# A four-image transformer layer on eight cores: the start of image 1 put in another order, with part of VectorE's and ScalarE's work given to GpSimd

## The chip, the cores and the metric

One Trainium2 chip, eight cores, each with its own part of the batch: 32 images with their texts, four of them on each core. No core talks to another. The metric is the device time of one launch in microseconds (us), that of the slowest core. Of the engines of a core, TensorE multiplies matrices into PSUM, VectorE, ScalarE and GpSimd work element by element, and SyncE issues DMAs; each runs its own list of instructions in order and waits on semaphores that the others raise.

## The reference

```python
h = tok(x)                                   # 196 patches of 768 values to 192, a first token ahead
h = concatenate([h, txt], axis=1)            # + 128 text tokens: 325 tokens of 192
h = h + attention(layernorm(h))              # 12 heads of 16, q and k normed and rotated, causal
h = h + ffn(layernorm(h))                    # one shared and three routed experts, inner 384, top 2
```

In attention, `y = softmax(q @ k.T * 0.12) @ v`, and the result is `y @ c_proj_w.T`. An expert is `silu(x @ gate) * (x @ up) @ down`. All inputs are 32-bit floats.

## The kernel before

The program is written out engine by engine; what stands in an engine's list is the order in which it runs. The 325 tokens (with one of padding, 326 columns) are held in three tiles of 128, 128 and 70. Where 32-bit accuracy is wanted, an operand is split into a high part, rounded for TensorE's faster format, and a low part, the rest; a copy makes the high part and a subtraction the low one.

The work is staged so that the attention of one image runs beside the FFN of the image before. Ahead of that is a start: images 0 to 2 are embedded, image 0 goes through its whole attention alone (`start_score`, `value`, `y_to_rows`, `divide_rows`, `y_to_cols`, `project_y`, `add_residual`, then the second norm), and q, k and v of image 1 are made beside it. Image 3 is embedded in pieces (`embed_last`). Then `turn(1)` to `turn(4)` follow. In turn i, TensorE runs twelve FFN units of image i-1 (`unit`, gate and up products of 128 inner columns, ten matmuls of 326 columns each), puts the scores of image i between them (`scores_after`), then the value matmuls of image i in three groups of four heads (`value`), the router and the down products.

In the first part of the program, y goes this way: `value` leaves y of four heads with heads along the partitions; a copy to `y_cols` (`start_keep_y`), transposes to rows of tokens (`y_to_rows`, all twelve heads together), a division by the sum of each head's exps (`divide_rows`), transposes back (`y_to_cols`), high and low part (`keep_high`, `keep_low`), the projection.

The first four of image 1's twelve scores are computed ahead of turn 1 (`early_score`, with the causal mask added on TensorE), and so is its first group of values. The FFN weights come in four pieces of three units, each split into a high part (`ffn_high` on ScalarE, or a copy on VectorE) and low parts (`split_ffn` on VectorE): piece 0 and 1 in the start, 2 and 3 in turn 1, behind the units in `SPLIT_BEHIND`; `unit` waits for the piece at units 3, 6 and 9. GpSimd issues the DMAs that double q of the first two images (`start_double_q`), computes the inverse roots of the norms (`inverse_root`, four small operations) and, in turn 1, multiplies the exps of image 1 by the causal mask (`mask_last`, `mask_full`). `keep_warm` runs matmuls whose result nobody reads.

## Time and profile before

| | us |
|---|---|
| median of three runs | 249.59 (248.94 to 249.73) |
| the profiled execution, whole | 250.64 |
| its span, first to last instruction, slowest core (core 1) | 248.8 |
| spans of the eight cores | 243.4 to 248.8 |
| busy in the span: TensorE, VectorE, ScalarE, GpSimd | 231.9, 163.8, 122.6, 60.7 |

The profile is of one execution. Lines such as L502 are lines of the program; a helper that issues all matmuls has one line, so the operands tell them apart: `probs,v_ones` is a value matmul, `qt,kt` and `qt_up,kt` a score, `const` with another operand a transpose in 32 bits, `ident_r,qk_split` a transpose of q or k, `once` an embedding, `wa_hi` alone a warm matmul, `xt,wf` an FFN unit. TensorE (PE) is busy for 93% of the span, but its list waits in the first 75 us, up to the first FFN unit, and here and there in turn 1.

### The profile page before, as it was taken

The numbers are of one execution on the slowest core, as the hardware profiler recorded it, in microseconds if no ns is written. First come the engines' busy times: TensorE is split into PE (matmuls) and PEld (weight loads), VectorE is DVE, ScalarE is ACT, GpSimd is POOL, SyncE is SP. The second block draws the span as 40 slices with busy tenths as digits, with TensorE's granted clock in tenths as the row PEclk, the third lists the DMA queues.
The fourth block names the chain that finished last, engine by engine and source line by source line (L and its number), as shares of the span: only waits on it lengthen the run. The fifth ranks groups of instructions, "written<-read, shape, count | busy, mean of one in ns | idle before, by whom it ended". The sixth has DMA issues, their size and how long they took to land.

```text
span 248.8 us, 4662 instructions; the slowest of 8 cores (243.4 to 248.8 us)
## 1 busy us (share of the span) xinstructions
PE 231.9 (93%) x1788; PEld 208.4 (84%) x1788; DVE 163.8 (66%) x452; ACT 122.6 (49%) x252; POOL 60.7 (24%) x102
## 2 busy tenths in 40 slices
PE   4897989989979989999999999999999999999994
PEld 1767979969958778998988879989888788999994
DVE  6047998936727876779984457799544566456752
ACT  2034866886556764354576862555666312132200
POOL 7020215003412750052026620620165202000000
PEclk9999998999999999999999999999999999999999
DMA  6999405002080000000123000001230000100001
GB/s 140 306 303 331 162 2 143 22 0 56 23 248 31 0 3 1 3 0 0 42 68 94 4 0 4 0 0 43 69 96 0 3 0 0 44 0 0 3 0 40
DMA packets 7542, 14.19 MB, mean 57 GB/s; under 512 B 1484, under 2 KB 5600, under 8 KB 7392
## 3 DMA queue, kind: packets, MB, share of 16 engines
q1 hardware_dynamic: 7008, 12.89, 16.8%
q0 software_dynamic: 512, 1.00, 1.7%
q8 instruction: 14, 0.23, 0.4%
q14 instruction: 8, 0.07, 0.1%
HBM read 8.89 MB, written 1.00 MB: 40 GB/s over the span
## 4 chain that ended last, share of the span: by engine, by line
PE 74%; DVE 11%; ACT 8%; issue 3%; DMA 3%; POOL 1%; POOLq 0%; DVEq 0%; ACTq 0%
PE ps L502 68%; PE ps L506 4%; DMA once<-in_first 3%; ACT wide L1015 2%; PE ps L785 1%; ACT qt_up L1006 1%; ACT qt L1006 1%; DVE o L1366 1%; DVE rms L1438 1%; DVE rms L1418 1%; ACT wf L1006 1%; DVE wf L1641 1%; ACT probs L1035 1%; DVE stats L1383 1%; POOL rstd L1265 1%
## 5 line engine op out<-in xcount | busy, mean ns | idle before, releaser
L502 PE MATMUL ps<-xt,wf 128*128 128x326 f32 (+1 forms) x480 | 81.1, 325 | 1.7 <-DVE ht L1347 0.7
L502 PEld LDWEIGHTS ps<-xt,wf 128*128 128x128 f32 (+1 forms) x480 | 68.9, 188 | 7.8 <-issue 3.8
L502 PE MATMUL ps<-w_down_s,ht 128*128 128x192 f32 (+1 forms) x288 | 50.1, 328 | 1.2 <-DVE o L1366 1.2
L502 PEld LDWEIGHTS ps<-w_down_s,ht 128*128 128x128 f32 (+1 forms) x288 | 44.2, 174 | 4.0 <-DVE o L1366 1.9
L1340 DVE SCALAR_TENSOR_TENSOR once<-once,ps 128x326 f32<-128x326 f32 x48 | 23.6, 492 | 30.6 <-ACT once L1023 30.4
L1035 ACT ACTIVATE probs<-ps 128x792 f32<-128x792 f32 (+1 forms) x48 | 31.5, 668 | 19.6 <-PE ps L502 19.2
L1023 ACT ACTIVATE once<-ps 128x326 f32<-128x326 f32 x48 | 21.3, 443 | 26.1 <-PE ps L502 25.9
L1347 DVE TENSOR_TENSOR ht<-once,ps 128x326 f32<-128x326 f32 x48 | 23.8, 495 | 1.6
L1257 POOL TENSOR_TENSOR probs<-probs,const 128x512 f32<-128x512 f32 x16 | 19.4, 1211 | 11.4 <-ACT probs L1035 11.4
L1015 ACT ACTIVATE wide<-h,rstd 128x192 f32<-128x192 f32 (+1 forms) x30 | 14.5, 521 | 11.5 <-POOL rstd L1269 11.5
L1366 DVE SCALAR_TENSOR_TENSOR o<-ps,route,o 128x192 f32<-128x192 f32 (+1 forms) x36 | 13.1, 408 | 7.2 <-PE ps L502 7.2
L502 PE MATMUL ps<-qt,kt 128*128 128x198 f32 (+4 forms) x72 | 17.0, 272 | 0.6 <-ACT probs L1035 0.5
L1263 POOL TENSOR_TENSOR rstd<-mean_var,power 128x3 f32<-128x3 f32 x8 | 1.6, 194 | 61.9 <-DVE mean_var L1388 61.9
L502 PE MATMUL ps<-qt_up,kt 128*128 128x198 f32 (+4 forms) x72 | 16.5, 264 | 0.0
L502 PE MATMUL ps<-probs,v_ones 128*32 128x326 f32 (+2 forms) x288 | 14.2, 334 | 0.7 <-ACT probs L1035 0.7
L502 PE MATMUL ps<-wa_hi,xt 128*128 128x288 f32 (+1 forms) x48 | 14.7, 319 | 0.1
L502 PE MATMUL ps<-once 128*128 128x192 f32 (+1 forms) x48 | 11.5, 398 | 2.5 <-DMA once<-in_first 2.5
L502 PEld LDWEIGHTS ps<-probs,v_ones 128*32 128x32 f32 (+1 forms) x288 | 8.2, 110 | 5.7 <-ACT probs L1035 0.8
L1250 POOL TENSOR_TENSOR probs<-probs,const 69x140 f32<-69x140 f32 x16 | 8.1, 505 | 20.3 <-ACT probs L1035 20.2
L502 PEld LDWEIGHTS ps<-qt,kt 128*128 128x128 f32 (+3 forms) x72 | 11.7, 171 | 1.4 <-ACT probs L1035 1.1
L502 PEld LDWEIGHTS ps<-once 128*128 128x128 f32 (+1 forms) x48 | 9.2, 208 | 4.0 <-issue 3.2
L502 PEld LDWEIGHTS ps<-qt_up,kt 128*128 128x128 f32 (+3 forms) x72 | 11.7, 172 | 0.1
(129 smaller groups left out, 370.5 us busy)
## 6 DMA issues: line engine op xcount, KB each, us to landing
ht<-in_w_ffn SPq DMA_DIRECT2D x2, 768.0 KB, 10.6
raw_apart<-in_w_ffn SPq DMA_DIRECT2D x2, 768.0 KB, 14.2
kt<-kt SPq DMA_DIRECT2D x16, 81.5 KB, 2.0
probs<-in_x_cols SPq DMA_DIRECT2D x2, 591.0 KB, 9.3
once<-in_first SPq DMA_DIRECT2D x2, 583.5 KB, 7.1
w_down_s<-in_w_down SPq DMA_DIRECT2D x1, 1152.0 KB, 7.7
probs<-in_w_rows SPq DMA_DIRECT2D x1, 772.0 KB, 8.1
out<-o SPq DMA_DIRECT2D x4, 192.0 KB
```

The lines of the kernel that those rows point to most:

```text
L502: return nc.tensor.matmul(dst, lhs, rhs, start=first, stop=last)
L506: return nc.tensor.transpose(dst, src, ident[0:n, 0:n])
L785: return nc.tensor.transpose(ps[:, bank, tile_cols(t)].bitcast(F32R), x, ident_r[0:c, 0:c])
L1006: return nc.scalar.activation(dst, src, ACT.Copy)
L1015: return nc.scalar.activation(dst, src, ACT.Identity, bias=coef[:, 3, t:t + 1], scale=coef[:, 0, t:t + 1])
L1023: nc.scalar.activation(tanh_g[:, k % 2, :], ps[:, GATE[k % 3], 0:COLS], ACT.Tanh, scale=0.5).then_inc(tanh_done.sem, 1)
L1035: nc.scalar.activation(dst, src, ACT.Exp, scale=ATTN_SCALE / ROOT_GAIN ** 2).then_inc(exp_done.sem, 1)
L1250: nc.gpsimd.tensor_tensor(d, d, shaped(causal[0:REAL2], [[0, 2], [1, COLS2]]), ALU.mult).then_inc(masked.sem, 1)
L1257: nc.gpsimd.tensor_tensor(d, d, shaped(causal[:], [[0, 2], [0, 2], [1, P]]), ALU.mult).then_inc(masked.sem, 1)
L1340: v.scalar_tensor_tensor(out=gated[:, k % 2, :], in0=tanh_g[:, k % 2, :], scalar=1.0, in1=ps[:, GATE[k % 3], 0:COLS], op0=ALU.add, op1=ALU ...
L1347: v.tensor_tensor(ht[:, k, :], gated[:, k % 2, :], ps[:, UP[k % 3], 0:COLS], ALU.mult).then_inc(h_ready.sem, 1)
L1366: last = v.scalar_tensor_tensor(out=o[0:c, t, :], in0=d, scalar=route[0:c, 6, t, e - 1:e], in1=o[0:c, t, :], op0=ALU.mult, op1=ALU.add)
```

## The change

It touches the start, from the loads up to turn 1, and through the places of scores and splits turn 1 itself.

- Warm matmuls: four load steps instead of three; 7 instead of 8 behind the embedding of image 2; 3 new ones ahead of the first turn of q and k of image 0; 2 instead of 6 ahead of the first score; 5 and 2 in place of 4, 4 and 4 ahead of turn 1.
- y of image 0: the copy of the second group of y is VectorE's. The last group's value matmuls run in the order of tiles 0, 2, 1, and only tile 1 waits for the last exp. The first eight heads are turned to rows, divided and (their 128 columns) turned back ahead of the last four heads. The turns of q and k of image 1 and the pieces of image 3's embedding are put behind that, in eight pieces instead of four.
- Image 1: two early scores instead of four, and their exps behind the copies of the second norm. The values of its first group are computed in turn 1.
- GpSimd: it copies V of image 1 (ScalarE before), and makes the low parts of the FFN pieces 1 and 2 (VectorE before). The high part of piece 2 is ScalarE's as before, behind unit 1 instead of unit 2. Piece 3 stays where it was.

```diff
-LOAD_STEPS, WARM_STEPS = 3, [8, 6, 4, 4]
+LOAD_STEPS, WARM_STEPS = 4, [7, 2, 3, 5, 2]
 HIDE = -2.0 ** 17
-SPLIT_BEHIND = {2: 2, 4: 3}
+SPLIT_BEHIND = {1: 2, 4: 3}
+POOL_SPLITS = (1, 2)
...
-EARLY_SCORES, EARLY_BANK, EARLY_VALUE_BANK = 4, [0, 6], 4
+EARLY_SCORES, EARLY_BANK = 2, [4, 6]
...
+START_ROWS_BANK, LAST_ROWS_BANK, START_PROJ_BANK = 2, 6, 2
...
+START_VALUE_BANK, VALUE_BEHIND = [6, 7, 6], {7: 0, 10: 1}
+DVE_KEEPS_Y = (1,)
+FIRST_HEADS = P // HEAD_DIM
...
+            def last_start_value():
+
+                pe.wait_ge(exp_done.sem, exp_done.at(0, 2 * PAIRS - 1))
+                pe.wait_ge(y_kept.sem, y_kept.at(0, 1))
+                start_value_tile(0, True, False)
+                start_value_tile(2, False, False)
+                start_rows((0, 1))
+                pe.wait_ge(exp_done.sem, exp_done.at(0, 2 * PAIRS))
+                start_value_tile(1, False, True).then_inc(value_done.sem, 1)
+
+
+            def start_value_tile(t, first, last):
+
+                k, at = REAL2 if t == 2 else P, [0, P_MID, P_LAST][t]
+                for j in range(GROUP):
+                    head, at_head = GROUP * 2 + j, GROUP * 2 + 2 * (j % 2) + j // 2
+                    done = mm(ps[SLOT * j:SLOT * j + SLOT, START_VALUE_BANK[2], TILE_AT[t]:COLS],
+                              v_ones[0:k, head // 6, t, head % 6, :], probs[0:k, at_head, at:at + COLS - TILE_AT[t]],
+                              first, last)
+                return done
+
+
+            def start_rows(groups):
+
+                pe.wait_ge(y_kept.sem, y_kept.at(0, groups[-1] + 1))
+                for t in range(TILES):
+                    n = TILE_COLS[t]
+                    for g in groups:
+                        bank, at = (LAST_ROWS_BANK, t * P) if g == GROUPS - 1 else (START_ROWS_BANK + t, g * P)
+                        last = turned(ps[0:n, bank, at:at + P], y_cols[:, g, tile_cols(t)], P)
+                last.then_inc(y_turned.sem if groups[-1] == GROUPS - 1 else s_first_rows, 1)
...
+            keep_warm(2, QKV_BANK[2])
...
-            value(2, 0, False, START_VALUE_BANK[2])
-            y_to_rows(0)
-            first_groups(1, START_KEEP_BANK[1])
+            last_start_value()
+            start_rows((2,))
+            pe.wait_ge(s_first_divided, 1)
+            turn_wide(0, y_wide(0), START_YT_BANK, yt_turned)
             pe.wait_ge(s_x[3], 16)
             embed_last(0)
-            y_to_cols(0, False, START_YT_BANK)
+            pe.wait_ge(y_ready.sem, y_ready.at(0, 1))
+            turn_wide(1, y_wide(0), START_YT_BANK, yt_turned)
+            embed_last(1)
+            first_groups(1, START_KEEP_BANK[1])
+            project_y(0, False, START_PROJ_BANK)
             for n in range(2, 4):
                 start_qk_turn(n, 1)
-            embed_last(1)
-            keep_warm(2, WARM_BANK[1])
-            project_y(0, False)
-            early_score(0)
-            embed_last(2)
-            early_score(1)
+            for part in range(2, 6):
+                embed_last(part)
             for n in range(4, 2 * GROUPS):
                 start_qk_turn(n, 1)
-            embed_last(3)
-            early_score(2)
-            keep_warm(3, WARM_BANK[1])
-            early_score(3)
-            keep_warm(3, WARM_BANK[1])
-            pe.wait_ge(exp_done.sem, exp_done.at(1, EARLY_SCORES - 1))
+            embed_last(6)
+            embed_last(7)
+            early_score(0)
+            keep_warm(3, START_YT_BANK + 1)
             norm2_turn(0)
-            pe.wait_ge(qt_kept.sem, qt_kept.at(1, GROUPS))
-            pe.wait_ge(kt_kept.sem, kt_kept.at(1, GROUPS))
-            value(0, 1, False, EARLY_VALUE_BANK)
+            early_score(1)
+            keep_warm(4, START_PROJ_BANK)
...
-            for n in range(2 * PAIRS):
+            for n in range(2 * PAIRS - 1):
                 exp(n, 0, START_SCORE_BANK[n])
-                if n in VALUE_BEHIND:
+                if n in VALUE_BEHIND and VALUE_BEHIND[n] not in DVE_KEEPS_Y:
                     start_keep_y(VALUE_BEHIND[n])
             start_qk_high(0, 1)
+            exp(2 * PAIRS - 1, 0, START_SCORE_BANK[2 * PAIRS - 1])
             start_qk_high(1, 1)
+            start_qk_high(2, 1)
             start_keep_y(2)
-            start_qk_high(2, 1)
-            act.wait_ge(s_v1, TILES)
-            for a in range(2):
-                copy(v_ones[:, a, :, :, 0:HEAD_DIM],
-                     o[:, :, a * HALF_V:(a + 1) * HALF_V].rearrange("p t (h d) -> p t h d", d=HEAD_DIM)).then_inc(v_kept.sem, a + 1)
-            start_keep_q(0, 1)
             for h in range(2):
                 keep_high(h, yt[:, 2 * h, :], START_YT_BANK + h, yt_turned, 0, yt_hi)
-            start_keep_q(1, 1)
-            for n in range(2):
-                exp(n, 1, EARLY_BANK[n % 2])
-            start_keep_q(2, 1)
-            for n in range(2, EARLY_SCORES):
-                exp(n, 1, EARLY_BANK[n % 2])
+            for g in range(GROUPS):
+                start_keep_q(g, 1)
             act.wait_ge(n2_ready.sem, n2_ready.at(0, 1))
             norm2(0)
             keep_n2_high(0)
-            keep_y(0, 1, EARLY_VALUE_BANK)
+            for n in range(EARLY_SCORES):
+                exp(n, 1, EARLY_BANK[n % 2])
...
+            def pool_split_ffn(j):
+
+                w, raw_w, n = split_units(j), raw_part(j), POOL_SPLITS.index(j)
+                pool.wait_ge(s_ffn_high, j + 1)
+                if n:
+                    pool.wait_ge(s_ffn_split[POOL_SPLITS[n - 1]], 1)
+                nc.gpsimd.tensor_tensor(w[:, :, 1], raw_w[:, :, 0], f32(w[:, :, 0]), ALU.subtract).then_inc(s_pool_split, 1)
+                for g, rows, done in ((0, slice(H, P), s_pool_split), (1, slice(0, H), s_ffn_split[j])):
+                    pool.wait_ge(s_pool_split, 2 * n + g + 1)
+                    low = w[rows, g:w.shape[1]:2, 2]
+                    nc.gpsimd.tensor_tensor(low, raw_w[rows, g:w.shape[1]:2, 1], f32(low), ALU.subtract).then_inc(done, 1)
...
+            pool.wait_ge(s_v1, TILES)
+            pool.wait_ge(value_done.sem, value_done.at(0, GROUPS))
+            for a in range(2):
+                nc.gpsimd.tensor_copy(
+                    v_ones[:, a, :, :, 0:HEAD_DIM],
+                    o[:, :, a * HALF_V:(a + 1) * HALF_V].rearrange("p t (h d) -> p t h d", d=HEAD_DIM)).then_inc(v_kept.sem, a + 1)
             start_double_q(0, 1)
             inverse_root(0, n2_moments, mean_var2, rstd2, n2_root, n2_ready)
             start_double_q(1, 1)
+            for j in POOL_SPLITS:
+                pool_split_ffn(j)
...
+            def divide_first_heads():
+
+                dve.wait_ge(s_first_rows, 1)
+                yr = ps[:, START_ROWS_BANK:START_ROWS_BANK + TILES, 0:2 * P].rearrange("p t (h s) -> p t h s", h=FIRST_HEADS)
+                invert_sums(yr, slice(0, FIRST_HEADS), s_first_roots)
+                dve.wait_ge(s_first_roots, 2)
+                v.tensor_tensor(y_wide(0)[:, :, 0:P].rearrange("p t (h d) -> p t h d", h=FIRST_HEADS), yr[:, :, :, 0:HEAD_DIM],
+                                shaped(row_sum[:], [[HEADS, TILES], [1, FIRST_HEADS], [0, HEAD_DIM]]), ALU.mult).then_inc(s_first_divided, 1)
...
-                    if i == 1 and k in SPLIT_BEHIND:
+                    if i == 1 and k in SPLIT_BEHIND and SPLIT_BEHIND[k] not in POOL_SPLITS:
                         split_ffn(SPLIT_BEHIND[k])
...
-            dve.wait_ge(s_ffn[1], 16)
-            v.tensor_copy(split_units(1)[:, :, 0:3:2, :], raw_part(1)).then_inc(s_ffn_high, 1)
-            for t in range(TILES):
-                low_part(t, 1)
-            divide_rows(0)
-            keep_k(0, 1, START_KEEP_BANK[1])
+            for g in DVE_KEEPS_Y:
+                dve.wait_ge(value_done.sem, value_done.at(0, g + 1))
+                v.tensor_copy(y_cols[:, g, :], ps[:, START_VALUE_BANK[g], 0:COLS]).then_inc(y_kept.sem, 1)
+            low_part(0, 1)
+            divide_first_heads()
+            low_part(1, 1)
+            divide_last_heads()
             for h in range(2):
                 keep_low(h, yt[:, 2 * h + 1, :], yt[:, 2 * h, :], START_YT_BANK + h, yt_hi, 0, yt_lo)
-            keep_k(1, 1, START_KEEP_BANK[1])
-            add_residual(0)
+                if h == 0:
+                    low_part(2, 1)
+            keep_k(0, 1, START_KEEP_BANK[1])
+            add_residual(0, START_PROJ_BANK)
             dve.wait_ge(h1_ready.sem, h1_ready.at(0, 1))
             moments(h1, stats2, stats2_chain, 0, rstd2, mean_var2, n2_moments)
+            keep_k(1, 1, START_KEEP_BANK[1])
             keep_k(2, 1, START_KEEP_BANK[1])
             dve.wait_ge(s_txt[3], 64)
             first_sum(3)
-            dve.wait_ge(n2_ready.sem, n2_ready.at(0, 1))
-            split_ffn(1)
+            dve.wait_ge(s_ffn[1], 16)
+            v.tensor_copy(split_units(1)[:, :, 0:3:2, :], raw_part(1)).then_inc(s_ffn_high, 1)
```

TensorE from the last value group of image 0 to the projection of y. `probs,v_ones` with 326, 198 and 70 columns are the tiles 0, 1 and 2 of four heads, `ht` is y in rows. Before:

```order
L502 MATMUL ps<-probs,v_ones 32x326 x4
L502 MATMUL ps<-probs,v_ones 32x198 x4
L502 MATMUL ps<-probs,v_ones 32x70 x4
L506 MATMUL ps<-const,y_cols 128x128 x6
L506 MATMUL ps<-const,y_cols 70x128 x3
L785 MATMUL ps<-ident_r,qk_split 128x128 x4
L785 MATMUL ps<-ident_r,qk_split 128x70 x2
L502 MATMUL ps<-once 128x192 x3
L506 MATMUL ps<-const,ht 128x128 x2
L506 MATMUL ps<-const,ht 128x70
```

The same place in the changed program:

```order
L510 MATMUL ps<-probs,v_ones 32x326 x4
L510 MATMUL ps<-probs,v_ones 32x70 x4
L514 MATMUL ps<-const,y_cols 128x128 x4
L514 MATMUL ps<-const,y_cols 70x128 x2
L510 MATMUL ps<-probs,v_ones 32x198 x4
L514 MATMUL ps<-const,y_cols 128x128 x2
L514 MATMUL ps<-const,y_cols 70x128
L514 MATMUL ps<-const,ht 128x128 x2
L514 MATMUL ps<-const,ht 128x70
L510 MATMUL ps<-once 128x192
L514 MATMUL ps<-const,ht 128x128 x2
L514 MATMUL ps<-const,ht 128x70
```

Six of the nine transposes of `y_cols` stand ahead of the middle tile's values now, and the turns of q and k behind both turns of `ht`.

ScalarE ahead of the second norm of image 0 (`qt`, `qt_up`: copies of q of image 1; `probs`: its exps; `wide`: the norm; `xt`: the norm's copy behind the turn). Before, behind the first copy of q and the two of `yt`:

```order
L1006 ACTIVATE qt<-ps 64x652
L1006 ACTIVATE qt_up<-ps 64x652
L1035 ACTIVATE probs<-ps 128x2x396
L1035 ACTIVATE probs<-ps 128x2x198
L1006 ACTIVATE qt<-ps 64x652
L1006 ACTIVATE qt_up<-ps 64x652
L1035 ACTIVATE probs<-ps 128x2x396
L1035 ACTIVATE probs<-ps 128x2x198
L1015 ACTIVATE wide<-h,rstd 128x192 x3
```

Now, behind the two of `yt` and the first two copies of q:

```order
L1053 ACTIVATE qt<-ps 64x652
L1053 ACTIVATE qt_up<-ps 64x652
L1062 ACTIVATE wide<-h,rstd 128x192 x3
L1053 ACTIVATE wide<-wide 128x3x64
L1053 ACTIVATE xt<-ps 128x326 x2
L1082 ACTIVATE probs<-ps 128x2x396
L1082 ACTIVATE probs<-ps 128x2x198
```

No exp stands ahead of the norm, and the two that are left stand behind its copies.

GpSimd at the beginning of turn 1, behind the last DMAs of q; the four `rstd` operations are an inverse root. Before:

```order
L411 DMA qt_up<-qt_up 32x2x326
L1263 TENSOR_TENSOR rstd<-mean_var,power 128x3
L1265 TENSOR_TENSOR rstd<-rstd,power 128x3
L1267 TENSOR_TENSOR rstd<-mean_var,rstd 128x3
L1269 TENSOR_TENSOR rstd<-rstd,power 128x3
L1250 TENSOR_TENSOR probs<-probs,const 69x2x70
```

Now:

```order
L419 DMA qt_up<-qt_up 32x2x326
L1352 TENSOR_TENSOR wf<-ht,wf 128x6x128
L1356 TENSOR_TENSOR wf<-ht,wf 64x3x128 x2
L1352 TENSOR_TENSOR wf<-raw_apart,wf 128x6x128
L1356 TENSOR_TENSOR wf<-raw_apart,wf 64x3x128 x2
L1303 TENSOR_TENSOR rstd<-mean_var,power 128x3
L1305 TENSOR_TENSOR rstd<-rstd,power 128x3
```

Both splits stand ahead of image 2's inverse root and of all masks.

## Rows read from the trace of the kernel before

**Rows 1.** Cores: span, and mean granted TensorE clock.

```profile
core 1: 248.8 us, clock 0.991
core 6: 243.4 us, clock 0.998
```

**Rows 2.** Windows, core 1: stretch, length, busy by engine, granted clock, DMA share, GB/s.

```profile
36.00:39.00 3.00, 3.00 (x19) 2.98 (x18) 2.43 (x4) 2.15 (x5) 2.25 (x4) 0.56 0.26 71
```

**Rows 3.** Timeline, core 1, first turn to score: start, length, operation, idle before and releaser.

```profile
33.78 1.68 PE L785 MATMUL ps<-ident_r,qk_split 128*128 128x128 f32 x12 [0.86 <-DVE qk_split L1463]
...
41.58 1.53 PE L502 MATMUL ps<-wa_hi 128*128 128x512 f32 x6
...
42.95 0.32 PE L502 MATMUL ps<-qt,kt 128*128 128x326 f32 x1
```

**Rows 4.** Timeline, core 6, the same place.

```profile
29.89 1.69 PE L785 MATMUL ps<-ident_r,qk_split 128*128 128x128 f32 x12 [0.86 <-DVE qk_split L1463]
...
37.59 0.32 PE L502 MATMUL ps<-qt,kt 128*128 128x326 f32 x1
```

**Rows 5.** Timeline, core 1, from the last exp of image 0 to the division.

```profile
52.97 0.50 ACT L1035 ACTIVATE probs<-ps 128x396 f32<-128x396 f32 x1
...
53.62 1.21 PE L502 MATMUL ps<-probs,v_ones 128*32 128x326 f32 x24 [0.68 <-ACT probs L1035]
...
55.39 1.21 PE L506 MATMUL ps<-const,y_cols 128*128 128x128 f32 x9 [0.55 <-ACT y_cols L1006]
...
57.06 1.02 DVE L1483 TENSOR_TENSOR ht<-ps,row_sum 128x576 f32<-128x576 f32 x2
...
57.70 0.71 ACT L1006 ACTIVATE qt_up<-ps 64x652 fp32r<-64x652 f32 x1
```

**Rows 6.** Timeline, core 1, from the embedding of image 3 to the first FFN units.

```profile
59.21 1.25 PE L502 MATMUL ps<-once 128*128 128x192 f32 x6
...
61.23 0.25 PE L502 MATMUL ps<-wa_hi,yt 128*128 128x192 f32 x1
...
62.52 0.56 DVE L1492 TENSOR_TENSOR h<-ps,h 128x384 f32<-128x384 f32 x1 [1.73 <-PE ps L502]
...
64.75 0.19 POOL L1263 TENSOR_TENSOR rstd<-mean_var,power 128x3 f32<-128x3 f32 x1 [4.03 <-DVE mean_var L1388]
...
66.25 0.19 POOL L1269 TENSOR_TENSOR rstd<-rstd,power 128x3 f32<-128x3 f32 x1
...
68.71 0.50 ACT L1035 ACTIVATE probs<-ps 128x396 f32<-128x396 f32 x1 [0.57 <-PE ps L502]
...
69.11 1.41 ACT L1015 ACTIVATE wide<-h,rstd 128x192 f32<-128x192 f32 x3
...
73.21 5.71 PE L502 MATMUL ps<-xt,wf 128*128 128x326 f32 x36 [0.24 <-DVE xt L1395]
```

**Rows 7.** Timeline, core 1, turn 1.

```profile
78.34 1.48 ACT L1006 ACTIVATE wf<-raw_apart 128x1536 fp32r<-128x1536 f32 x1
...
80.99 1.12 DVE L1641 TENSOR_TENSOR wf<-raw_apart,wf 64x384 fp32r<-64x384 f32 x2
...
82.40 1.18 POOL L1257 TENSOR_TENSOR probs<-probs,const 128x512 f32<-128x512 f32 x1
...
85.43 1.58 POOL L1257 TENSOR_TENSOR probs<-probs,const 128x512 f32<-128x512 f32 x1 [1.43 <-ACT probs L1035]
...
85.97 2.19 DVE L1641 TENSOR_TENSOR wf<-raw_apart,wf 64x384 fp32r<-64x384 f32 x2
...
89.15 0.42 PE L502 MATMUL ps<-xt,wf 64*128 64x326 f32 x2 [0.72 <-DVE ht L1347]
...
95.79 1.22 PE L502 MATMUL ps<-probs,v_ones 128*32 128x326 f32 x24
```

**Rows 8.** Timeline, core 1, turn 2: two even scores that follow each other.

```profile
139.23 0.31 PE L502 MATMUL ps<-qt,kt 64*128 64x326 f32 x1
...
142.12 0.31 PE L502 MATMUL ps<-qt,kt 64*128 64x326 f32 x1
```

More of the change, by code:

```diff
@@ L229, in build @@
         s_rows_split = ctx.enter_context(nc.semaphore("rows_split"))
-        s_ffn_split = ctx.enter_context(nc.semaphore("ffn_split"))
+        s_ffn_split = [ctx.enter_context(nc.semaphore(f"ffn_{j}_split")) for j in range(SPLIT_PARTS)]
         s_clear = ctx.enter_context(nc.semaphore("buffers_cleared"))
@@ L567, in unit @@
                     else:
-                        pe.wait_ge(y_kept.sem, y_kept.at(1, 1))
+                        pe.wait_ge(exp_done.sem, exp_done.at(1, 1))
                 elif k == 2:
+                    if not later(b):
+                        pe.wait_ge(exp_done.sem, exp_done.at(1, 2))
                     if A:
@@ L691, in value @@
             def value(g, b, F, bank=None):
-                if g == 0 or b == 1 and g == 1:
+                if g == 0:
                     pe.wait_ge(v_kept.sem, v_kept.at(b, TILES))
@@ L698, in value @@
                     pe.wait_ge(exp_done.sem, exp_done.at(b, 2 * PAIRS))
-                if b == 0 or b == 1 and 4 * g + 4 <= EARLY_SCORES:
+                if b == 0:
                     pe.wait_ge(exp_done.sem, exp_done.at(b, 4 * g + 4))
@@ L846, in turn @@
                 if A:
-                    for g in range(1 if i == 1 else 0, GROUPS):
+                    for g in range(GROUPS):
                         if g == 2:
@@ L907, in embed_last @@
             def embed_last(part):
-                t, n = part // 2, (P, SEEN1)[part // 2]
-                for j in range(part % 2 * HALF_KT, (part % 2 + 1) * HALF_KT):
+                t, n = part // 4, (P, SEEN1)[part // 4]
+                for j in range(part % 4 * KT // 4, (part % 4 + 1) * KT // 4):
                     last = mm(ps[0:n, START_EMBED_BANK[3], t * DIM:(t + 1) * DIM], x_part(3, j, slice(t * P, t * P + n)),
                               w_tok_part(j), j == 0, j == KT - 1)
-                if part == 3:
+                if part == 7:
                     last.then_inc(s_first_embedded, 1)
@@ L920, in start_qk_turn @@
                 kept = (qt_kept, kt_kept)[n % 2]
-                if later(b) and n >= 4:
-                    pe.wait_ge(h1_ready.sem, h1_ready.at(0, 1))
-                elif later(b) or n >= 4:
+                if later(b):
+                    if n == 3:
+                        pe.wait_ge(qt_kept.sem, qt_kept.at(b, 1))
+                    elif n == 4:
+                        pe.wait_ge(kt_kept.sem, kt_kept.at(b, 1))
+                    elif n == 5:
+                        pe.wait_ge(qt_kept.sem, qt_kept.at(b, 2))
+                elif n >= 4:
                     pe.wait_ge(kept.sem, kept.at(b, 1))
@@ L1107, in turn @@
                 if A:
-                    for g in range(1 if i == 1 else 0, GROUPS):
+                    for g in range(GROUPS):
                         if g == 2:
@@ new lines, in divide_last_heads @@
+            def divide_last_heads():
+                n = HEADS - FIRST_HEADS
+                dve.wait_ge(y_turned.sem, y_turned.at(0, 1))
+                yr = ps[:, LAST_ROWS_BANK, 0:TILES * P].rearrange("p (t h s) -> p t h s", t=TILES, h=n)
+                invert_sums(yr, slice(FIRST_HEADS, HEADS), row_chain.sem)
+                dve.wait_ge(row_chain.sem, row_chain.at(0, 2))
+                for at in (P, DIM):
+                    last = v.tensor_tensor(y_wide(0)[:, :, at:at + REST].rearrange("p t (h d) -> p t h d", h=n),
+                                           yr[:, :, :, 0:HEAD_DIM],
+                                           shaped(row_sum[:], [[HEADS, TILES], [1, n], [0, HEAD_DIM]], FIRST_HEADS), ALU.mult)
+                last.then_inc(y_ready.sem, 1)
@@ L1641, in split_ffn @@
                     last = v.tensor_tensor(low, raw_w[rows, g:w.shape[1]:2, 1], f32(low), ALU.subtract)
-                last.then_inc(s_ffn_split, 1)
+                last.then_inc(s_ffn_split[j], 1)
             def start_rotate(b):
```

33 lines of the change are left out of this document (20 added, 13 removed).

## The prediction

> **What bounds the kernel now.** I read the cores first [rows 1]. Core 1 is the slowest with 248.8 us and a mean granted clock of 0.991; core 6 needs 243.4 us at 0.998. Next I read the timeline of core 1 from the first turn of q and k of image 0 (33.78 us) to the first score (42.95), which is 9.17 us [rows 3]. On core 6 the same piece takes 29.89 to 37.59, so 7.70 us [rows 4]. The windows give the reason: core 1 has a granted clock of 0.56 from 36 to 39 us, most of it at the lower of the two levels, 1.2 GHz [rows 2]. It fell behind a wait of TensorE of 0.86 us ahead of the first turn [rows 3]. So 1.47 us of the slowest core is a clock that fell, and I call it the dip.
>
> From the first score to the first FFN unit (73.21) are 30.26 us [rows 3, 6]. Here a chain runs, and TensorE is fed by it: the last exp of image 0 (52.97), the value matmuls behind it, the copy of y, nine transposes, the division (57.06), six transposes back, the projection (61.23), the residual (62.52), the moments, GpSimd's inverse root (64.75 to 66.44) [rows 5, 6]. Then the chain stops: the norm's scaling starts only at 69.11, because ScalarE still has four early exps of image 1 in its queue, the last of which starts at 68.71 [rows 6]. From the scaling to the first unit are 4.10 us.
>
> The rest is turn 1, in which TensorE is near full, with waits such as the 0.72 us at 89.15 for VectorE [rows 7]; behind it the other turns are untouched by the change.
>
> **Ahead of the scores.** Of six warm matmuls (128x512) ahead of the first score two are left. Six start at 41.58 and the score at 42.95 [rows 3]; the six have 1.53 us with their drain, and four less are worth 4 x 0.21 = 0.85 us. The operands of the first score come by DMAs issued well ahead of that, and ScalarE is not later than the score, so I take all of it. Three warm matmuls, 0.64 us, go into the 0.86 us wait ahead of the first turn: they end before it and cost nothing, and if that cover is gone the first turn is late by at most 0.64. What they do to the clock is the open point; I take it that the wait shrinks to some 0.2 us and that the dip, 1.47 us, mostly goes. The fourth load matmul stands under the wait for the first norm, and one warm matmul less under the embedding of image 2; both at nothing, with 0.3 us at most.
>
> **From the scores to the first unit.** I count from the first score, S. The last exp stays at S + 10.0 [rows 3, 5]. Before, all value matmuls (1.21 us) stood behind it; now only the middle tile does, 198 of 594 columns, 0.4 us, but the other two and the first six transposes are in the way on TensorE, so the last copy of y starts at S + 11.9, as before. Behind it are now three transposes instead of nine (1.21 us for nine, so 0.8 us less), and a division of four heads instead of twelve, about 1.05 instead of 1.45 us out of the 1.02 of the two multiplications and the reciprocals ahead of them. That gives y at S + 14.2 instead of S + 15.1 [rows 5]. GpSimd's two copies of V now run beside the division; against VectorE's low part of q and k they may cost 0 to 0.6 us, I take 0.2: S + 14.4. The first half of y has been turned back ahead of that; the second needs its three transposes, one copy and one subtraction of ScalarE and VectorE, and the projection starts at S + 15.9. Before, it stood at 61.23, S + 18.3, behind three embedding matmuls (1.25 us) and four warm ones [rows 6]. Gain here: 2.4 us.
>
> The residual comes 1.29 us behind the projection's start and the moments end 2.23 us later (62.52 to 64.75), so at S + 19.4. GpSimd has to issue the four DMAs of q ahead of the root; they wait for the first copy of q at S + 17.3 and end at about S + 19.6, so the root costs 0.2 us of that and ends at S + 21.4 (1.69 us, 64.75 to 66.44).
>
> ScalarE is the other side. It no longer has the early exps ahead of the norm, but all three copies of q, and the last waits for TensorE: projection 1.55, two turns 0.5, six embedding matmuls 1.9 (0.32 each, from 1.25 for three with the drain), one turn 0.25, which is S + 20.2; then two copies of 0.71 [rows 5, 6]. The norm starts at S + 21.7, where it stood at S + 26.16. With 4.10 us behind it unchanged the first unit starts at S + 25.8 instead of S + 30.26: 4.45 us. Behind a later stall this would be less: two things meet at S + 21.4 and 21.7, so if the copies of q hide nothing more, the root is next. The bounds are 3.6 us (V's copies cost the full 0.6 and the chain slips 0.3 once more) and 4.7.
>
> What stood in the gap and is moved: the value matmuls of the first four heads of image 1, which ran ahead of the first unit, and two of the four early scores go into turn 1. The two remaining early exps stand behind the norm's copies, where ScalarE waits for the first unit anyway.
>
> **Turn 1.** The value matmuls lie at its end, with nothing beside them, 1.0 to 1.2 us (a group runs 1.22 us with its drain [rows 7]). Two more scores go into the units. In turn 2 a score of even number comes every 2.89 us, one and a half units [rows 8]; a plain unit is 10 of the 36 matmuls in 5.71 us, 1.5 [rows 6], so one and a half are 2.2 and two scores are 0.5 to 0.8 us; I take 0.65.
>
> VectorE loses two splits of FFN weights, and GpSimd gets them. No row shows GpSimd's time for them. A multiplication of 512 columns takes it 1.18 us alone and 1.58 with VectorE at work [rows 7]; by columns a split of 768 + 2 x 384 is 3.5 to 4.7 us, I take 3.8. The first has its weights at S + 23.3 and GpSimd free at S + 24.0; it ends by S + 28.7 at the worst, and unit 3, which waits for it, is at S + 30.1: hidden. The second waits for ScalarE's copy of its weights (1.48 us [rows 7]), which now stands behind unit 1 and ends 5.2 us behind the first unit's start; it ends at 9.1 to 10.0, and unit 6 starts at about 10.2: hidden, with 0.2 to 1.1 us to spare. The copy behind unit 1 instead of unit 2 takes some 0.35 us of wait from the scores. Behind the second split on GpSimd are queued the root for image 2, which ScalarE wants only at unit 6, and the masks of image 1, which nobody wants before the values.
>
> VectorE keeps the third split, and it collides. The two half splits there take 1.12 us at 80.99 and 2.19 at 85.97, where GpSimd's mask of 1.58 us runs in the same stretch [rows 7]; units wait for that at 89.15. GpSimd's masks are now later and stand closer, so the third split may wait for up to three of them: 0 to 1.2 us more, I take 0.4. Turn 1 in all: 1.1 + 0.65 - 0.35 + 0.4 = 1.8 us longer, between 1.0 and 2.7.
>
> The Trainium skill, "SBUF — State Buffer", section "Who interferes with whom", says that a VectorE operation with two SBUF inputs and a GpSimd operation that reads SBUF exclude each other for the whole instruction, while a plain VectorE operation with at most one SBUF input does not contend. By that rule, which speaks against moving work to GpSimd, each of the three parts of the last split waits for a whole mask, and the sum would have the 1.2 us and not the 0.4, 245.4 in all; that is the milder case in the third rival. The trace agrees so far (2.19 against 1.12 us).
>
> **The sum.** 0.85 + 1.47 + 4.45 - 1.8 = 5.0 us. The profiled execution took 250.64 us and its slowest core 248.8; the median of the runs shown is 249.59, 0.4% less. I set the sum against the median: 244.6 us (245.6 for an execution like the profiled one).
>
> **Rivals.** *The clock still falls on the slowest core*, at the same place or in the new y stretch, where TensorE waits about 0.7 us twice between transposes. For it: 0.86 us of wait were enough at 33.78. Against it: the wait there shrinks to a quarter, and core 6 had the same 0.86 us without a fall [rows 1, 4]. It gives back 1.2 to 1.5 us: 246.0.
>
> *The y chain gains only half*, because GpSimd's queue (V, then q's DMAs, then the root) or the turns of q are later than I put them. Then the norm starts at S + 23.5 to 24, the first unit 2.2 us earlier instead of 4.45: 246.8. Against it: both ends have rows.
>
> *GpSimd becomes the bound in turn 1*, the case that is slower than before. Unit 6 waits for the second split, which starts 5.3 us after the first unit and must be done at 10.2. Beyond 4.9 us each microsecond of that split costs one. The gain of 5.0 is used up at 9.9 us a split, 2.6 times what I take; from there the kernel is slower, with 12 us it takes 251.7. Against it: the 1.18 us for 512 columns would have to be a far better rate than that of a subtraction. A mild form of it, in which the third split of VectorE waits for every mask (0.8 us more) and unit 6 for 0.4 us, is 245.8.
>
> *The change does nothing where it counts*: the doublings of q and k or the embedding of image 3 release the first unit at the old time, S + 30. Then only 0.85 and the dip are gained and turn 1 is paid, 249.1 to 250.5. Against it: the DMAs are issued before S + 20 in my account, 2.5 us after the first copy of q.
>
> **Chances.** Forecast 0.45; the clock falls 0.25; half the y chain 0.12; mild collisions 0.08; slower by GpSimd 0.06; nothing gained 0.04. Range: the lower end is the forecast with the better bounds, 4.7 for the chain and 1.1 for turn 1, 243.6, less 0.3 for the medians; the upper one takes in the clock and half the chain, 247.2. Changes of 0.3%, 0.75 us, are what a measurement of this kernel can tell from none. Faster by more 0.90, within 0.03, slower 0.07.
>
> **What would show it.** The first score 6.9 us behind the first turn and a clock of 1.00 on the slowest core there (8.3 with the dip). The first unit 25.8 us behind the first score; the norm's scaling waiting for a copy of q on ScalarE, or for the root. GpSimd's splits at 1.7 and twice 0.95 us, and no wait of unit 3 or 6. The third split of VectorE longer than 3.2 us. The values of turn 1 start 23.3 us behind the first unit (before 22.58, [rows 6, 7]), with one group more behind them. The sum would be wrong with a clock that falls elsewhere, or a wait at unit 6.

## The result, and the profile after

The changed kernel takes 251.45 us (median of six runs, 250.34 to 252.46), the kernel before 249.59 beside it; the ratio is 1.0074, 95% interval 1.0046 to 1.0102. Executions in which the cores of one die show a lower clock, and which take up to 28 us longer, are left out of all times below. The change makes the kernel slower, by 0.7%, where 244.6 us and a range of 243.3 to 247.2 were predicted. The profiled execution took 250.74 us, with a span of 249.0 on core 2.

The span of the slowest core in five stretches, each from one kind of TensorE instruction to the next (first turn of q and k, first score, first FFN unit, router of image 0 in turn 1, end). The last column is the first experiment below, on core 2 too.

| us | before, core 1 | predicted | after, core 2 | masks held |
|---|---|---|---|---|
| up to the first turn of q and k | 33.78 | unchanged | 32.74 | 32.56 |
| first turn to first score | 9.17 | 6.85 | 6.87 | 6.88 |
| first score to first FFN unit | 30.26 | 25.8 | 26.63 | 26.65 |
| first unit to router | 23.73 | 25.5 | 30.15 | 24.04 |
| router to end | 151.9 | unchanged | 152.6 | 153.1 |
| span | 248.8 | | 249.0 | 243.3 |

The start gained 5.9 us (2.30 and 3.63), and turn 1 lost 6.4. (The first row is no work of the change: it differs by up to 3.9 us between the cores of one execution.) The cores tell that something new happened everywhere: not one is left at 1.00, where before core 4 was at 1.000 and core 6 at 0.998 [rows 1].

```profile
core: us from the first to the last instruction, mean granted TensorE clock
core 0: 246.2 us, clock 0.986
core 1: 246.8 us, clock 0.993
core 2: 249.0 us, clock 0.986
...
core 6: 245.3 us, clock 0.993
```

The windows of core 2 (stretch, length, busy by engine, granted clock, DMA share, GB/s) put it in turn 1. TensorE is busy for 6.55 of 10 us there, at a clock of 0.66; it is nearly full before and full after:

```profile
66.00:80.00 14.00, 13.30 (x93) 12.13 (x94) 8.36 (x18) 9.55 (x17) 11.20 (x14) 1.00 0.28 94
80.00:90.00 10.00, 6.55 (x31) 5.58 (x32) 7.02 (x11) 3.40 (x8) 4.06 (x5) 0.66 0.00 0
90.00:100.00 10.00, 10.00 (x124) 8.32 (x121) 4.76 (x20) 5.24 (x12) 1.78 (x3) 1.00 0.01 2
```

The chain that ended last runs there through the third FFN split of VectorE (L1729 and L1732; L1638 and L1641 before), then the two operations that stand behind it in VectorE's list and make the operand of a down product (`ht`), then TensorE. Columns: start, length, what.

```profile
77.64 3.45 DVE wf L1729
81.09 0.01 issue
81.10 1.86 DVE wf L1732
...
82.97 0.55 DVE wf L1732
83.52 0.41 DVE once L1401
83.94 0.03 issue
83.96 0.50 DVE ht L1408
84.47 0.04 issue
84.51 15.50 PE ps L510 x142
```

What GpSimd does in that time, from the timeline of core 2 (start, length, operation, idle before and its releaser):

```profile
73.37 2.11 POOL L1356 TENSOR_TENSOR wf<-raw_apart,wf 64x384 fp32r<-64x384 f32 x2
...
77.10 0.46 POOL L1290 TENSOR_TENSOR probs<-probs,const 69x140 f32<-69x140 f32 x1
77.51 1.18 POOL L1297 TENSOR_TENSOR probs<-probs,const 128x512 f32<-128x512 f32 x1
78.66 0.46 POOL L1290 TENSOR_TENSOR probs<-probs,const 69x140 f32<-69x140 f32 x1
79.08 1.19 POOL L1297 TENSOR_TENSOR probs<-probs,const 128x512 f32<-128x512 f32 x1
80.23 1.18 POOL L1290 TENSOR_TENSOR probs<-probs,const 69x140 f32<-69x140 f32 x1
81.37 1.17 POOL L1297 TENSOR_TENSOR probs<-probs,const 128x512 f32<-128x512 f32 x1
```

The second FFN split ended at 75.48, the inverse root came behind it, and then the masks of image 1's exps, late and with no gap. VectorE's first subtraction of 128x768 was due at 77.64, when the mask of 77.51 had just begun. It took 3.45 us, and two more masks (78.66, 79.08) began and ended in that time at their normal length; only the one of 80.23 is long (1.18 for 0.46). In the kernel before the same subtraction took 0.96 us, when GpSimd stood idle up to 85.43 [rows 7]. On core 1 there:

```profile
84.99 0.96 DVE L1638 TENSOR_TENSOR wf<-raw_apart,wf 128x768 fp32r<-128x768 f32 x1 [0.35 <-ACT wf L1006]
```

The whole split took 5.9 us (77.64 to 83.52) instead of 3.2, and TensorE ran dry:

```profile
78.43 1.47 PE L510 MATMUL ps<-xt,wf 128*128 128x326 f32 x8
...
84.51 0.64 PE L510 MATMUL ps<-xt,wf 64*128 64x326 f32 x2 [3.44 <-DVE ht L1408]
```

That is the place of the 0.72 us at 89.15 [rows 7]. Behind it the clock falls on every core: from 80 to 90 us it is 0.66 on cores 0, 2, 3, 5 and 0.83 on cores 1, 4, 6, 7, and the first value comes 27.9 to 28.0 us behind the first unit on the former and 27.0 to 27.1 on the latter (before 22.53 to 22.60).

Two smaller waits are new. In the start the fifth score waits on every core for 0.47 to 0.67 us, on core 3:

```profile
40.79 0.39 PE L510 MATMUL ps<-qt,kt 128*128 128x326 f32 x1 [0.55 <-DMA qt_up<-qt_up]
```

And behind the router 151.7 to 153.1 us are needed instead of 151.8 to 152.0. On six of eight cores an issue of a doubling of k by SyncE takes 1.2 to 1.7 us, 28 us behind the router, and TensorE then waits for a k; before, all twelve issues of doublings there take at most 0.7. On core 1:

```profile
122.00 1.64 SPq L468 DMA_DIRECT2D kt<-kt  x1
...
125.79 0.39 PE L510 MATMUL ps<-qt,kt 64*128 64x326 f32 x1 [0.82 <-DMA kt<-kt]
```

### The profile page after: what moved, and what is told of

Its sections match the earlier page's. It is cut to its first block, busy times and chain, and to the rows that moved or that the text cites. A ratio compares the mean times of both kernels' runs of the same rounds, so it can differ in the third digit from the quotient of the medians.

```text
span 249.0 us, 4643 instructions; the slowest of 8 cores (245.3 to 249.0 us)
## 1 busy us (share of the span) xinstructions
PE 232.2 (93%) x1777; PEld 207.0 (83%) x1777; DVE 163.5 (66%) x450; ACT 121.3 (49%) x249; POOL 70.8 (28%) x112
## 4 chain that ended last, share of the span: by engine, by line
PE 72%; DVE 13%; ACT 6%; DMA 3%; issue 3%; POOL 1%; SPq 1%; POOLq 0%; DVEq 0%; ACTq 0%
PE ps L510 67%; PE ps L514 4%; DMA once<-in_first 2%; DVE wf L1729 1%; ACT wide L1062 1%; PE ps L828 1%; DMA kt<-kt 1%; DVE o L1427 1%; DVE rms L1499 1%; DVE rms L1479 1%; DVE wf L1732 1%; ACT qt_up L1053 1%; ACT probs L1082 1%; ACT qt L1053 1%; DVE stats L1444 1%
## 5 line engine op out<-in xcount | busy, mean ns | idle before, releaser
L510 PE MATMUL ps<-xt,wf 128*128 128x326 f32 (+1 forms) x480 | 83.6, 332 | 4.5 <-DVE ht L1408 3.4
L510 PEld LDWEIGHTS ps<-xt,wf 128*128 128x128 f32 (+1 forms) x480 | 70.4, 193 | 11.5 <-issue 4.5
L1082 ACT ACTIVATE probs<-ps 128x792 f32<-128x792 f32 (+1 forms) x48 | 31.4, 667 | 22.0 <-PE ps L510 21.8
L1297 POOL TENSOR_TENSOR probs<-probs,const 128x512 f32<-128x512 f32 x17 | 20.2, 1188 | 12.3 <-ACT probs L1082 12.3
L510 PEld LDWEIGHTS ps<-qt,kt 128*128 128x128 f32 (+3 forms) x72 | 12.2, 180 | 2.9 <-ACT probs L1082 1.3
L510 PE MATMUL ps<-wa_hi,xt 128*128 128x288 f32 (+1 forms) x48 | 13.9, 305 | 0.1
L510 PEld LDWEIGHTS ps<-qt_up,kt 128*128 128x128 f32 (+3 forms) x72 | 12.2, 180 | 0.0
```

The lines of the kernel that those rows point to most:

```text
L510: return nc.tensor.matmul(dst, lhs, rhs, start=first, stop=last)
L1082: nc.scalar.activation(dst, src, ACT.Exp, scale=ATTN_SCALE / ROOT_GAIN ** 2).then_inc(exp_done.sem, 1)
L1297: nc.gpsimd.tensor_tensor(d, d, shaped(causal[:], [[0, 2], [0, 2], [1, P]]), ALU.mult).then_inc(masked.sem, 1)
```

## The experiments

The theory (A) is that the third split is shut out by masks that the two splits on GpSimd have made late and dense. Against it stands that ScalarE's copy or the scores in the units cause the wait (B). Open besides are whether held masks would be late themselves (D), and what the wait and the fallen clock cost apart.

**Masks held.** GpSimd begins the masks of turn 1 only when the third split is done.

```diff
                     if A and (i > 1 or p >= EARLY_PAIRS):
+                        if i == 1 and p == EARLY_PAIRS:
+                            pool.wait_ge(s_ffn_split[3], 1)
                         mask_last(p, i)
```

> The changed kernel with one wait more: GpSimd does not begin its masks of turn 1 before VectorE has finished the third FFN split. Theory A (the third split is shut out by GpSimd's masks, which now run back to back because the two splits on GpSimd came ahead of them): the three instructions of the split take about 2.1 us (0.96 + 1.12) instead of 5.9, TensorE's wait of 3.44 us there falls under 0.4, the granted clock from 80 to 90 us stays at 1.00, the first value comes 22.5 to 23.3 us behind the first FFN unit instead of 27.0 to 28.0, and the kernel takes 246 to 246.8 us. Theory B (the wait comes from ScalarE's late copy of the third part, or from the scores inside the units): the split gets short but TensorE still waits 2 us or more, and the time stays at 250 or above. Theory D (the masks are then late themselves): no wait at the split, but the values come later than 24.5 us behind the first unit, 248 us or more.

Measured: 245.43 us, ratio to the kernel before 0.982 (0.9784 to 0.9855). The first value comes 21.8 to 21.9 us behind the first unit on all cores, 5.2 to 6.2 less than in the changed kernel and sooner than expected. VectorE and GpSimd on core 2:

```profile
77.50 0.96 DVE L1731 TENSOR_TENSOR wf<-raw_apart,wf 128x768 fp32r<-128x768 f32 x1 [0.35 <-ACT wf L1053]
78.48 1.12 DVE L1734 TENSOR_TENSOR wf<-raw_apart,wf 64x384 fp32r<-64x384 f32 x2
```

```profile
79.68 0.46 POOL L1290 TENSOR_TENSOR probs<-probs,const 69x140 f32<-69x140 f32 x1 [2.69 <-DVE wf L1734]
```

TensorE is full in the window from 80 us on, and its clock stays up:

```profile
80.00:90.00 10.00, 10.00 (x106) 8.41 (x105) 6.34 (x14) 7.31 (x17) 7.59 (x10) 1.00 0.01 2
```

ScalarE's copy releases the split as late as before (0.35 us of idle against 0.34), and the scores are the same; the split takes 2.1 us and TensorE's wait is gone. B falls. GpSimd stood idle for 2.69 us ahead of its masks and the values did not wait for it, so D falls too. One wait more makes this kernel 6 us faster than the changed one, and faster than the one before.

**Warm matmuls in the wait.** The collision stays, but TensorE isn't idle in it.

```diff
                 if after:
+                    if not later(b) and k == 7:
+                        pe.wait_ge(exp_done.sem, exp_done.at(1, 8))
+                        for n in range(14):
+                            mm(ps[:, 0, 0:512], wa_hi[:, 0:P], wa_hi[:, 0:512], True, True)
                     pe.wait_ge(h_ready.sem, h_ready.at(b, k - 1))
```

> The changed kernel with 14 matmuls of 128x512 on data already there, put at the place where TensorE waits 3.44 us in turn 1 (into a bank whose scores have been read, so nothing is changed in the result). The split and its collision stay. If the fall of the clock behind the wait is a price of its own: the split still takes 5.9 us, the matmuls behind it run at 1.00, and the first value comes 25 to 25.8 us behind the first FFN unit instead of 27.0 to 28.0: 1.5 to 2.5 us less, 248.3 to 249.5 us. If the wait alone is the price: 27 us and 250.5 to 251.5 us stay. If the wait is not the split's at all, TensorE waits elsewhere in turn 1 by the same amount.

Measured: 248.37 us, ratio 0.994 (0.9915 to 0.9964). TensorE on core 2, and the windows there:

```profile
78.28 3.47 PE L510 MATMUL ps<-wa_hi 128*128 128x512 f32 x14
81.78 0.42 PE L510 MATMUL ps<-xt,wf 64*128 64x326 f32 x2
```

```profile
64.00:78.00 14.00, 13.54 (x97) 12.14 (x95) 9.07 (x18) 9.70 (x16) 11.23 (x15) 1.00 0.19 78
78.00:88.00 10.00, 9.97 (x62) 8.42 (x63) 7.53 (x13) 5.02 (x11) 4.39 (x6) 1.00 0.00 0
```

The split still takes 5.9 us (3.42 and 2.44) and the place is as long as the wait was, but the matmuls behind it run at the full 2.4 GHz and the first value comes 25.5 to 25.6 us behind the first unit. So against the 21.85 of the experiment before, the wait costs 3.7 us, and the fall of the clock another 1.5 (cores at 0.83) or 2.4 (cores at 0.66). The rest of this kernel's gain lies behind the router: 151.8 to 152.0 us on all cores. The sixth experiment (more TensorE instructions) bears on that.

**The second split back on VectorE.**

```diff
-POOL_SPLITS = (1, 2)
+POOL_SPLITS = (1,)
```

> The changed kernel with only the first FFN split on GpSimd; the second goes back to VectorE. Theory A: GpSimd reaches its masks 4 us sooner and has gaps between them when the third split comes, so that VectorE's two splits take 2.1 to 3.5 us each, TensorE waits at most 1.2 us, the clock stays at 1.00, the first value comes 22.5 to 23.5 us behind the first unit, and the kernel takes 246 to 247 us. Theory B (GpSimd's splits have nothing to do with it): the wait of over 3 us stays, 250 us or more. A third way: the second split meets GpSimd as the third does now, and the wait only moves, 248 to 250 us.

Measured: 247.26 us (246.49 to 248.31), ratio 0.9882 (0.9839 to 0.9925); the first value at 24.0 us. On core 2 VectorE's last split, and the two waits of TensorE:

```profile
78.28 0.96 DVE L1729 TENSOR_TENSOR wf<-raw_apart,wf 128x768 fp32r<-128x768 f32 x1 [0.34 <-ACT wf L1053]
79.26 2.19 DVE L1732 TENSOR_TENSOR wf<-raw_apart,wf 64x384 fp32r<-64x384 f32 x2
```

```profile
75.07 0.42 PE L510 MATMUL ps<-xt,wf 64*128 64x326 f32 x2 [0.93 <-DVE ht L1408]
...
82.43 0.41 PE L510 MATMUL ps<-xt,wf 64*128 64x326 f32 x2 [0.71 <-DVE ht L1408]
```

With 4 us less work on GpSimd the masks have gaps again, and the collision is the one of the kernel before to 0.01 us (0.96 and 2.19 [rows 7]). It is GpSimd's backlog that makes the difference. The time is 0.3 us above what was expected, and the value 0.5: the second split on VectorE has a wait of its own behind it (0.93). Neither the changed kernel, where GpSimd makes this split, nor the kernel before, where VectorE makes it a unit later, has that wait.

**The kernel before, masks held.**

```diff
+                        if i == 1 and p == EARLY_PAIRS:
+                            pool.wait_ge(s_ffn_split, SPLIT_PARTS)
```

> The kernel before with one wait more: GpSimd does not begin its masks of turn 1 before VectorE has finished its third FFN split. It measures the price of the collision in the kernel before. Theory A: the last two instructions of the third split take 1.1 us instead of 2.19, TensorE's wait of 0.72 us there goes, and the first value comes about 0.7 to 1.0 us sooner behind the first unit: 248.7 to 249.0 us. If the masks become the bound (they then begin some 5 us later): the first value comes later than 22.6 us behind the first unit, and the kernel is slower, 250 to 252 us.

Measured: 248.86 us, ratio 0.9959 (0.9934 to 0.9984); the first value at 21.6 us on all cores, where it was at 22.53 to 22.60. The two half splits take 1.12 us, and there is no wait of TensorE behind them. So the collision was there before too and cost 1.0 us.

**No warm matmuls ahead of the first turn** (masks held). It undoes the part that was to keep the clock up in the start; two small matmuls at the start, not shown, keep the count of instructions about even.

```diff
-LOAD_STEPS, WARM_STEPS = 4, [7, 2, 3, 5, 2]
+LOAD_STEPS, WARM_STEPS = 4, [7, 2, 0, 5, 2]
```

> The changed kernel with the masks held as in the first experiment, and without the three warm matmuls (128x512) ahead of the first turn of q and k of image 0, which the change had put there; two small matmuls at the start of the kernel, in a wait of 1.91 us for the image, keep TensorE's count of instructions about even. If the warm matmuls are why the clock no longer falls ahead of the first score: TensorE waits some 0.8 us ahead of the first turn, the granted clock falls there on part of the eight cores, and on these the stretch from the first turn to the first score is 8.3 us, with 6.9 on the others. If the fall had another cause: 6.9 us on all eight cores and no fall.

Measured: 246.22 us (two executions), ratio 0.9862 (0.9829 to 0.9895). First turn to first score is 8.24 to 8.26 us on cores 2, 3 and 4, and 6.78 to 6.80 on the others. Core 2, TensorE and the windows:

```profile
30.71 1.54 PE L828 MATMUL ps<-ident_r,qk_split 128*128 128x128 f32 x10 [1.08 <-DVE qk_split L1528]
```

```profile
33.00:36.00 3.00, 3.00 (x18) 2.98 (x18) 2.31 (x4) 2.03 (x5) 2.25 (x4) 0.53 0.26 74
```

The dip returns with the wait. In the changed kernel the wait there is 0.25 us and no core falls, so this step of the prediction did what it said. But the dip is not worth its full 1.47 us here: from the first turn to the first FFN unit the three cores need 34.2 to 34.3 us and the others 33.4 to 33.5, so 0.8 more, as a later first score finds its fifth without a wait.

**More TensorE instructions** (masks held). At the start, in a wait of 1.91 us for the image, seven small matmuls of 32-bit operands; in the trace they are 14 matmuls, with as many loads of weights:

```diff
+            for n in range(7):
+                mm(ps[:, WARM_BANK[0], 0:64], ones[:, 0:P], ones[:, 0:64], True, True)
```

> The changed kernel with the masks held as in the first experiment, and with seven small matmuls more (128x64, 14 instructions on TensorE) at the start of the kernel, in a wait of 1.91 us for the image. On the cores of the first experiment an issue of a doubling of k by SyncE takes 0.9 to 1.9 us instead of 0.58, 28 us behind the router, wherever a packet of instructions arrives in that microsecond; in the kernel before the packet arrives at 24 to 25. Theory: the packet is TensorE's code, so 14 instructions more move it to about 24, no issue takes over 0.7 us, and the rest behind the router is 151.7 to 152.0 us on all cores (151.9 to 153.2 in the first experiment): 244.4 to 245.2 us. Rival: the packet belongs to another engine or its place goes by time, and nothing changes: 245.4 us.

Measured: 249.85 us, ratio 1.0014 (0.9992 to 1.0036). The expected step is right and the total is wrong. Behind the router all cores need 151.8 to 152.0 us, and every issue takes at most 0.7 us. But from the first score to the first unit it is 28.9 to 33.7 us instead of 26.7. On core 1, the fifth score, the DMA queues from 38 to 39 us (packets, MB, share), and the windows behind:

```profile
41.11 0.38 PE L510 MATMUL ps<-qt,kt 128*128 128x326 f32 x1 [1.32 <-DMA qt_up<-qt_up]
```

```profile
q0 software_dynamic: 31, 0.08, 43.2%
q1 hardware_dynamic: 80, 0.08, 23.6%
q8 instruction: 1, 0.02, 5.7%
```

```profile
42.00:50.00 8.00, 8.00 (x61) 6.73 (x60) 3.85 (x12) 4.34 (x7) 0.00 (x0) 0.57 0.00 0
50.00:60.00 10.00, 9.08 (x75) 5.66 (x75) 4.29 (x12) 3.83 (x8) 1.12 (x2) 0.66 0.01 2
```

The line `instruction` is the packet of code. With 14 matmuls more such packets come earlier: the one that met the doublings of k in turn 2 no longer does, and one that came 4 to 6 us behind the first score (masks held) now comes within 2 us behind it, on all cores, among the doublings of q. The fifth score waits 1.23 to 1.75 us instead of 0.5, and the clock falls in the scores.

**Five warm matmuls ahead of the first score instead of two** (masks held).

```diff
-LOAD_STEPS, WARM_STEPS = 4, [7, 2, 3, 5, 2]
+LOAD_STEPS, WARM_STEPS = 4, [7, 5, 3, 5, 2]
```

> The changed kernel with the masks held as in the first experiment, and with five warm matmuls ahead of the first score instead of two, so the first score starts 0.64 us later. Theory (the fifth score waits for a DMA that doubles q of the third pair, which does not come sooner because the first score does, so that most of the 0.85 us of fewer warm matmuls was given back): the wait of 0.5 us at the fifth score goes, first turn to first score is 7.5 us, first score to first FFN unit 26.05 instead of 26.7, their sum stays within 0.15 us of 33.55, and the time stays at 245.4 us. Rival (the first score sets the chain): the sum is 34.2 us and the time 246.0 us.

Measured: 245.21 us, ratio 0.9823 (0.9799 to 0.9846). First turn to first score is 7.56 us, first score to first unit 25.97 to 26.21, their sum 33.5 to 33.8. The fifth score has no wait on core 2:

```profile
40.38 0.36 PE L510 MATMUL ps<-hidden,ident_r 128*128 128x128 f32 x2
40.57 0.36 PE L510 MATMUL ps<-qt,kt 128*128 128x326 f32 x1
```

On four cores of the changed kernel the profile puts the wait of the fifth score down to an exp of ScalarE; but the exps start behind the first score, and would have kept their distance to it, so what it waits for is the DMA. So 0.64 us of warm matmuls are free there: three of the four that the change took away had covered a DMA.

**Both: five warm matmuls, and two of the small matmuls at the start** (masks held).

> The changed kernel with the masks held, five warm matmuls ahead of the first score, and two small matmuls (four instructions) in the wait of 1.91 us at the start: seven TensorE instructions more than in the first experiment. Theory (packets of TensorE's code come at a count of its instructions; where one falls into a burst of small DMAs it delays them): the packet in turn 2 comes ahead of 26 us behind the router and the rest behind the router is 151.7 to 152.0 us on all cores, while the packet among the scores of image 0 comes 3 us or later behind the first score, after the doublings of q, so that first turn to first FFN unit stays within 0.15 us of 33.55; 244.5 to 245.0 us, the fastest of these kernels. Rival: seven instructions are too many and the packet meets the doublings of q as with 14: a wait of 1 us at the fifth score, the clock falls, 247 us or more. Or too few: as in the first experiment, 245.2 us.

Measured: 244.77 us (243.79 to 246.65), ratio 0.9812 (0.977 to 0.9854). The steps are as expected: 151.8 to 152.0 us behind the router and 33.5 to 33.7 from first turn to first unit, on all cores. The time lies in the expected range, but doesn't tell this kernel from the one with the masks held (244.67 to 246.19); the up to 1.3 us that a core gains behind the router are within the spread of the executions.

## Why the prediction was wrong

**The step that failed** is the collision in turn 1: "the third split may wait for up to three of them: 0 to 1.2 us more, I take 0.4". The first of the split's three instructions alone waited for three masks, and the second (1.86 us for 0.56) was held up once more. The place cost 6.1 us (30.15 against 24.04 to the router): 3.7 of wait and, on core 2, 2.4 of clock. As the kernel before already paid 1.0 us there, the term came out at 5.1 us more. Two errors are in it. I priced three masks at 1.2 us in all, where the rows that I quoted had 1.18 for one of them, and took the collision of before as the pattern, in which GpSimd had two masks to do and then waited 0.33 us for an exp; with a queue of masks ready it went from operation to operation and VectorE stayed out. And I asked what a wait does to the clock only in the start, though 0.86 us of wait had been enough there [rows 2, 3].

The Trainium skill, "SBUF — State Buffer", section "Who interferes with whom", says that such operations of the two engines exclude each other and that the one that issues first has the ports for its whole instruction. I weighed it as one mask for each part of the split. The trace agrees that they exclude each other, but the first part alone took 3.45 us for 0.96, with two more masks begun while it waited.

**The rivals.** The time came out close to the 251.7 us of *GpSimd becomes the bound*, but by luck and not by its mechanism: that one had unit 6 wait for a slow split on GpSimd. A split took 4.0 us (1.85 and 2.09 with what lies between; I took 3.8) and neither unit 3 nor unit 6 waited. Its mild form had the right collision at 1.2 us instead of 5.1 (the 0.4, and 0.8 more), and a chance of 0.08. *The clock still falls* did not come true where it was told, in the start; the clock fell in turn 1, behind the wait.

**Turn 1 otherwise.** I took 1.4 us more for scores and values, without the collision. With the masks held it is 0.3 (24.04 against 23.73), but this is without the collision that cost the kernel before 1.0; so 1.3, close to the term.

**First turn to first score.** 6.87 us, as worked out, and the dip went from all cores by the warm matmuls that I doubted. But "the operands of the first score come by DMAs issued well ahead of that, ... so I take all of it" was asked of the first score alone; the fifth waits for the doubling of its q, and 0.64 of the 0.85 us came back.

**First score to first unit.** S is the first score. Predicted S + 25.8, measured S + 26.6 to 26.8. The order of events is as told, with the norm right behind the third copies of q on ScalarE. The whole chain is late from its head: the last exp came at S + 10.68 where I had left it at S + 10.0, because of that same fifth score, and then y's projection at S + 16.5 (15.9), the norm at S + 22.45 (21.7). Of 4.45 us 3.63 came. With five warm matmuls, where that wait is gone, core 2 has the last exp at S + 10.02, the projection at S + 15.84, the norm at S + 21.79 and the first unit at S + 25.97: the chain is as I worked it out, and the fifth score was what I had left out.

**In sum** the change with the masks held, 245.43 us, is 1.8% under the kernel before. These 4.5 us look like the 5.0 predicted, but holding the masks also takes away the 1.0 us that the kernel before paid in its collision. Against the kernel before with its masks held, 248.86 us, the change gains 3.4 us, where the prediction without its 0.4 has 5.4. The rest is in part known: up to the first unit core 2 gained 5.9 us on core 1 of before instead of the 6.8 added up, three of the eight cores of before had no dip to lose, and up to 1.2 us went behind the router. So the start's order of events held and its size fell short, and the term of 0.4 us came out at 5.1, thirteen times as large, and turned the sign.

## What to carry to other kernels

Work given to an idle engine delays what stands behind it in that engine's list, and if this then runs without gaps, it can shut out another engine as VectorE was shut out here; ask of every such move what its queue looks like afterwards, and hold back work that nobody is waiting for until the urgent operation is through. A wait of TensorE should be priced with the clock behind it, here 1.5 to 2.4 us on top of 3.7. Where warm matmuls stand ahead of a stage, look at the operands of its later instructions too before calling them removable.

## What the runs showed that was not expected

GpSimd kept VectorE out over several operations: 3.45 us for a subtraction that takes 0.96 alone, with masks of 0.46 and 1.19 us begun and ended in between.

Instructions added to TensorE's list move the packets of code, and where one arrives in a burst of small DMAs these are late. On the cores of the changed kernel where an issue of SyncE is long, a packet arrives 28 us behind the router, on the other two at 27; with 14 matmuls more (in two kernels: the warm matmuls in the wait, and the small ones at the start) it is at 25, as before, and no issue is long. The counts go with it: up to the router the trace of core 2 has 1312 matmuls and loads of weights in the kernel before, 1315 in these two kernels and 1301 in the last experiment, all without a long issue, and 1287 to 1293 in the changed kernel and its variants that have one. That the packet holds TensorE's code is inferred from this; why an issue of SyncE is held up by it, the traces don't show. With the masks held, the 14 matmuls at the start cost 4.4 us (249.85 against 245.43), through a wait that grew by 0.7 to 1.2 us and a clock that fell behind it.
